# Register loads spread over the engines, one expert loaded earlier, extra expert blocks half split: a gated cross-attention and mixture-of-experts kernel

## The chip, the cores and the metric

One Trainium2 chip, all 8 of its cores. Each core computes one of the eight sequences of the batch, 512 tokens of 512 channels, with its own copy of the weights. The time of a run is that of the slowest core, in device microseconds.

## The reference, cut to what matters

The block is a gated cross-attention followed by a gated transformer block (attention with rotated keys, then a mixture of experts). Only the experts matter here. Every token `xf` (after a norm) goes through one shared expert and through the two routed experts, out of eight, that its gate prefers:

```python
def _experts(x_flat, Wg, Wu, Wd):
    g = silu(einsum('nc,eci->nei', x_flat, Wg))
    u = einsum('nc,eci->nei', x_flat, Wu)
    return einsum('nei,eic->nec', g * u, Wd)
shared = mean(_experts(xf, sWg, sWu, sWd), axis=1)
topk_p, topk_i = top_k(softmax(xf @ Wgate + expert_bias), 2)
comb = sum(one_hot(topk_i, 8) * (topk_p / sum(topk_p))[..., None], axis=1)
routed = einsum('ne,nec->nc', comb, _experts(xf, Wg, Wu, Wd))
```

The result is `x + tanh(g_ffn) * (y + shared + routed)` per token, `y` being what the norm of the experts was taken of. 512 channels go in, an expert has 256 inner channels, and all values are float32.

## The kernel before, in words

Each engine has one instruction stream, written out by hand; semaphores order the streams against each other. The two attentions fill the first 265 us of the trace. What follows is the stage that the change touches.

**Products of float32.** TensorE has two ways to them here. A value can be split in a main part (ScalarE copies it to a rounded format, `float32r`) and a rest (VectorE subtracts the main part from the value); three single-pass products, main with main, rest with main, main with rest, then stand for one (`TERMS`, line 38). Or the unsplit float32 values go in, and TensorE makes four passes of them, which the trace shows as two records for one product.

**Shared expert and routing (lines 1665 to 1689).** TensorE computes the shared expert for all 512 tokens with split values (`wide`, line 1572), the gate's logits (`logits`), and the shared down products (`down`, line 1589, four of them, of 128 tokens each). Between them VectorE (lines 1106 to 1182) picks the two experts of each token and counts ranks. Tokens of one expert are put into blocks of 128 rows, called slots: eight first slots, one for each expert, and up to seven extra ones for experts with over 128 tokens, 15 in all (`SLOTS`), whether they are filled or not. A product with one-hot rows (`rows_and_shares`, line 1609) turns this into row numbers (`row_at`, line 1175) and shares for each slot. `over_from` (line 1182) holds, for each extra slot, at which column of `raws` its expert's weights start.

**The slots.** GpSimd gathers the 128 rows of a slot from memory with an indirect DMA (`gather`, line 536) two slots ahead. TensorE turns them (`turn_rows`, line 1619), ScalarE copies them to `pT` (`s_main_of`, line 771), VectorE makes the rest (`rest_of_rows`, line 1185), and TensorE multiplies with the gate and up weights in two halves of the channels (`gate_up`, line 1626). ScalarE makes the silu (line 779), VectorE the product with up (`s_hidden_of`, line 1190), TensorE turns it (`turn_hidden`, line 1645), ScalarE copies it (`sh_main_of`, line 786), and TensorE makes the down product, unsplit (`s_down`, line 1654). VectorE scales it by the shares into one of two buffers (`take_rows`, line 1196), and GpSimd adds the buffer to the output rows in memory, by an indirect DMA with an add (`scatter`, line 545). A scatter waits for the scatter before it, and a take for the scatter two before it.

For the first eight slots the weights are split too: ScalarE makes their main part in two halves (`s_gu_mains`, line 759), VectorE the rest (`rest_of_gu`, line 1097), into one of two buffers `expert_w`. The seven extra slots take unsplit rows (`pT_whole`) and unsplit weights, which TensorE finds at `starts`: seven registers loaded from `over_from`, one after the other, at line 1692, after the first rows are turned and before the first gate product. Each load is a read of the number, a computation on registers and a check of its bounds.

**The order in the loop.** In step i of the loop at line 1693 TensorE makes the first half of slot i, turns the hidden part of slot i-1 and the rows of slot i+1, makes the second half of slot i and the down product of slot i-1. ScalarE (line 811): silu of i-1, weights of i+1, hidden copy of i-1, rows of i+1. VectorE (line 1221): hidden of i-1, first half of the weights' rest of i+1, take of i-2, second half, rest of the rows of i+1. Ahead of its loop VectorE has four base sums (`x_tok` plus the gated `y`, line 1212), the additions of the shared expert (`shared_sum`), the rest of the rows of slot 0 and of the weights of slot 1.

**The loads of the experts (lines 311 to 327).** All eight raw experts lie side by side in `raws`, 1.5 MB each, on top of buffers of the attentions. SyncE issues expert 4 early, experts 0 to 3 once the scores of the second attention are done, expert 5 after the fourth shared down product, expert 6 after the rows for the gathers are stored in memory, expert 7 after the base sums. Expert 5's place overlaps `prob[:, 0]`, the probabilities of the second attention, which later holds the silu and hidden values of the shared expert (line 135). The store of the rows is issued by ScalarE (line 805); GpSimd waits for it before the first gather.

## Time and profile before

| what | value |
|---|---|
| median of 3 runs | 412.92 us (412.52 to 414.8) |
| the profiled execution: its own time | 415.0 us |
| its span on the slowest core (core 4) | 413.3 us |
| spans of the other cores | 408.9 to 412.0 us |
| mean granted TensorE clock of core 4 | 0.974 |
| busy share: TensorE, VectorE, ScalarE, GpSimd | 88%, 52%, 37%, 39% |
| moved by DMA, whole span | 36.38 MB, mean 88 GB/s |

Spans and timelines are those of core 4, and times in them count from its first instruction. The own time of the execution is what a run reports; it holds 1.7 us more than the span. A matmul's end in the trace is modelled and holds the drain behind its last column, so back-to-back products are better read from start to start. A timeline row gives the start, the time that the group covers, engine and line, operation, the tiles written and read with their shape, a count, and in brackets how long the engine stood idle before and what ended that.

### The profile page before, as it was taken

To read this page: it belongs to the slowest core of one execution; us is meant where nothing else is said; L and a number is where in the kernel's file an instruction comes from. 1 tells how busy PE (TensorE), PEld (TensorE's weight loads), DVE (VectorE), ACT (ScalarE), POOL (GpSimd) and SP (SyncE) were. 2 spreads that over 40 slices of the span, in tenths; PEclk is the share of its full clock that TensorE was granted. 3 is DMA by queue.
4 is the path that set the end of the run, shared out by engine and by line. 5 is a ranking of instruction groups with operands and counts; after the bars stand their busy time and mean duration, and the time that the engine had idled before them with its cause. 6 is when DMAs were issued, how large, how long until landed. Compare 5 with 4: busy or idle time off the path is not lost.

```text
span 413.3 us, 6852 instructions; the slowest of 8 cores (408.9 to 413.3 us)
## 1 busy us (share of the span) xinstructions
PE 363.6 (88%) x2793; PEld 225.2 (54%) x2793; DVE 215.4 (52%) x410; ACT 152.0 (37%) x235; POOL 160.2 (39%) x176
## 2 busy tenths in 40 slices
PE   2689999999999688999999999899938999999930
PEld 1466674343445576776555555568716776455410
DVE  1375664697733854554355555663892885211210
ACT  1446234566655114112344534254103664122100
POOL 1245760016185117217244743463030454444321
PEclk9999999999999999999999999999986999999995
DMA  7980230001100000002640000298259935555432
GB/s 140 304 286 12 76 103 2 1 2 49 56 2 0 0 2 1 2 2 73 189 149 2 2 3 0 71 326 270 75 139 317 280 56 99 102 96 85 65 47 40
DMA packets 13887, 36.38 MB, mean 88 GB/s; under 512 B 1312, under 2 KB 1312, under 8 KB 12960
## 3 DMA queue, kind: packets, MB, share of 16 engines
q1 hardware_dynamic: 8864, 25.18, 19.9%
q0 software_dynamic: 3600, 8.14, 11.2%
q10 hardware_dynamic: 1392, 2.62, 1.7%
q8 instruction: 22, 0.36, 0.4%
q14 instruction: 9, 0.07, 0.1%
HBM read 29.39 MB, written 6.55 MB: 87 GB/s over the span
## 4 chain that ended last, share of the span: by engine, by line
PE 55%; DMA 23%; DVE 6%; issue 5%; POOL 5%; ACT 3%; SPq 0%; POOLq 0%; DVEq 0%; ACTq 0%
DMA out<-sums,row_at 17%; PE banks L53 15%; PE banks L1288 11%; PE banks L1296 8%; PE banks L1383 6%; PE banks L1370 5%; PE banks L1392 4%; DMA prob<-in_W_k 3%; DMA v<-rows_of_y,row_at 3%; PE banks L1640 1%; PE banks L1300 1%; POOL arena L359 1%; ACT prob L656 1%; POOL prob L468 1%; DVE neg_max L884 1%
## 5 line engine op out<-in xcount | busy, mean ns | idle before, releaser
L884 DVE TENSOR_REDUCE neg_max<-banks 128x1 f32<-128x512 f32 (+3 forms) x128 | 69.0, 585 | 41.8 <-PE banks L1300 26.9
L656 ACT ACTIVATE prob<-banks 128x1024 f32<-128x1024 f32 (+3 forms) x64 | 54.3, 862 | 66.1 <-PE banks L1288 65.9
L1296 PE MATMUL banks<-qk 32*128 32x512 f32 (+2 forms) x384 | 60.2, 395 | 0.2
L1288 PE MATMUL banks<-qk 32*128 32x512 f32 (+2 forms) x384 | 50.4, 392 | 3.5 <-DVE neg_max L884 1.6
L1288 PEld LDWEIGHTS banks<-qk 32*128 32x128 f32 x384 | 27.7, 183 | 37.2 <-issue 20.1
L551 POOL DMA_INDIRECT out<-sums,row_at x15 | 24.8, 1656 | 46.8 <-DMA out<-sums,row_at 41.2
L53 PE MATMUL banks<-xT,arena 128*128 128x512 f32 (+1 forms) x180 | 41.2, 382 | 1.8 <-ACT v L586 1.1
L1296 PEld LDWEIGHTS banks<-qk 32*128 32x128 f32 x384 | 33.5, 183 | 6.1 <-DVE neg_max L884 3.6
L53 PEld LDWEIGHTS banks<-xT,arena 128*128 128x128 f32 x180 | 31.4, 188 | 9.2 <-ACT v L586 1.9
L1640 PE MATMUL banks<-arena 128*128 128x512 f32 x96 | 30.4, 458 | 4.3 <-DVE arena L1103 4.3
L468 POOL TENSOR_SCALAR_AFFINE_SELECT prob<-prob 128x256 f32<-128x256 f32 x32 | 14.4, 455 | 41.9 <-ACT prob L656 41.8
L541 POOL DMA_INDIRECT v<-rows_of_y,row_at x15 | 16.2, 1078 | 36.1 <-DVE share L1177 17.3
L1383 PE MATMUL banks<-prob,ones 128*32 128x512 f32 (+3 forms) x256 | 28.8, 522 | 0.9 <-POOL prob L468 0.9
L1370 PE MATMUL banks<-prob,v 128*32 128x512 f32 (+3 forms) x256 | 28.9, 524 | 0.4 <-POOL prob L468 0.4
L1661 PE MATMUL banks<-raws,v 128*128 128x512 f32 (+1 forms) x60 | 28.3, 594 | 0.6 <-ACT v L791 0.6
L1630 PE MATMUL banks<-raws,spare 128*128 x56 | 26.3, 593 | 0.0
L1392 PE MATMUL banks<-arena,oT 128*128 128x512 f32 x96 | 23.6, 398 | 2.9 <-DVE oT L929 2.9
L909 DVE RECIPROCAL o_norm<-sums 128x128 f32<-128x128 f32 (+1 forms) x18 | 21.8, 1210 | 7.4 <-ACT sums L685 7.4
L1640 PEld LDWEIGHTS banks<-arena 128*128 128x128 f32 x96 | 19.2, 208 | 10.8 <-issue 7.1
L387 POOL TENSOR_TENSOR o_norm<-sums,o_norm 128x512 f32<-128x512 f32 x6 | 7.9, 1310 | 41.2 <-DVE o_norm L909 41.2
L1194 DVE TENSOR_TENSOR o_norm<-banks,o_norm 128x256 f32<-128x256 f32 x15 | 6.4, 424 | 32.1 <-ACT o_norm L784 32.1
L1392 PEld LDWEIGHTS banks<-arena,oT 128*128 128x128 f32 x96 | 17.6, 188 | 9.9 <-DVE oT L929 3.7
(213 smaller groups left out, 631.2 us busy)
## 6 DMA issues: line engine op xcount, KB each, us to landing
raws<-in_experts SPq DMA_DIRECT2D x8, 1536.0 KB, 17.7
stage<-in_Wq SPq DMA_DIRECT2D x2, 1024.0 KB, 5.6
stage<-in_ctx SPq DMA_DIRECT2D x2, 512.0 KB, 7.0
prob<-in_W_k SPq DMA_DIRECT2D x2, 512.0 KB, 13.4
x_tok<-in_x SPq DMA_DIRECT2D x1, 1024.0 KB, 15.6
stage<-in_W_q SPq DMA_DIRECT2D x2, 512.0 KB, 19.1
v<-in_W_v SPq DMA_DIRECT2D x1, 1024.0 KB, 19.6
stage<-in_W_proj SPq DMA_DIRECT2D x1, 1024.0 KB, 19.1
```

Of the source, the lines that this page charges most:

```text
L53: last = pe.matmul(out, stationary(a, k), moving(b, k), start=(n == 0), stop=(n == 3 * len(chunks) - 1))
L551: nc.gpsimd.indirect_dma_start(out, bass.IndirectOffsetOnAxis(row_at[:, slot:slot + 1], 0), row_out[i % 2], None, compute_op=ALU.add).then ...
L656: nc.scalar.activation(prob[:, k % 2, 2 * p:2 * p + 2, q0:], banks[:, 2 * p:2 * p + 2, at:at + T - q0], ACT.Exp, scale=(D2 if causal else ...
L884: nc.vector.tensor_reduce(neg_max_of[:, h:h + 1, t], bank[at][:, 0:(t + 1) * P if causal else T], AX_X, ALU.max, negate=True).then_inc(s.m ...
L1288: return pe.matmul(to, *terms[n], start=(n == 0), stop=(n == len(terms) - 1))
L1296: return pe.matmul(to[:, 0:width], *terms[n], start=(n == 0), stop=(n == len(terms) - 1 and not causal), skip_group_check=causal)
L1370: last = pe.matmul(bank[PV_BANK][head(h), first:], v[:, k, c:c + HD], prob[:, place % 2, h, first:], start=(place == 0), stop=(place == TT ...
L1383: last = pe.matmul(bank[SUM_BANK][head(h), first:], ones[:], prob[:, place % 2, h, first:], start=(place == 0), stop=(place == TT - 1), sk ...
L1392: product = pe.matmul(bank[out_bank[t]], oT[:, a_, g, t * P:(t + 1) * P], w[:, b_, g, :], start=(g == 0 and n == 0), stop=(g == G - 1 and ...
L1630: last = pe.matmul(bank[i % 2], pT_whole[i % 2][:, k], raws[:, bass.ds(starts[i - E], WE)][:, 2 * k * I:2 * (k + 1) * I], start=(k == 0), ...
L1640: last = pe.matmul(bank[i % 2], pT[i % 2][:, a_, k], w_[:, b_, 2 * k * I:2 * (k + 1) * I], start=(k == 0 and n == 0), stop=(k == KC - 1 an ...
L1661: last = pe.matmul(bank[6 + i % 2], sT[i % 2][:, j], raw[:, GU + j * C:GU + (j + 1) * C], start=(j == 0), stop=(j == IC - 1))
```

## The change

The register loads are taken apart. TensorE loads three of its seven ahead of the first turning, two behind it, and two behind the first gate products. ScalarE and VectorE now load the same seven numbers too, ScalarE in step 2 of its loop, VectorE in step 3.

In the extra slots the first half of the channels is now split: ScalarE makes main parts of half of the gate and up weights (`half_main`) and of half of the rows, VectorE their rests (`half_rest`, `rest_of_half`), and TensorE makes three single-pass products for each of two chunks. The second half stays unsplit, four passes. TensorE now waits for the rests of an extra slot.

The product that gives the row numbers moves from behind the second to behind the first shared down product. Two of the four base sums move to the front of VectorE's routing work. Silu and hidden values of the shared expert get a buffer of their own, so expert 5 can be loaded once the probabilities of the second attention have been used.

```diff
@@ buffers
-    sb("below_spare", [P, 14336])
+    sb("below_shared", [P, 12288])
+    shared_parts = sb("shared_parts", [P, 2, IC, T])
-    silu, hidden = prob[:, 0, 0:IC], prob[:, 0, IC:2 * IC]
+    silu, hidden = shared_parts[:, 0], shared_parts[:, 1]
-    pT_whole = [spare[:, n * C:(n + 1) * C].rearrange("p (k c) -> p k c", k=KC) for n in range(2)]
+    pT_half = [view(14336 + 1536 * n, (2, KC // 2, P)) for n in range(2)]
+    pT_whole = [spare[:, 512 * (n + 1):512 * (n + 1) + 2 * P].rearrange("p (k c) -> p k c", k=KC // 2) for n in range(2)]
@@ SyncE
-        sp.wait_ge(down_sum, TT)
+        sp.wait_ge(b.pv_done, G)
+        sp.wait_ge(b.sum_done, TT * G)
         load_raw(5)
@@ ScalarE
+        def half_main(i, at):
+            w = expert_w[(i + 1) % 2]
+            act.wait_ge(s_gu_sum, SEEN + i - 1)
+            nc.scalar.activation(w[:, 0, 0:GU // 2], raws[:, bass.ds(at, WE)][:, 0:GU // 2],
+                                 ACT.Copy).then_inc(s_gu_main, 1)
...
-            to = pT[i % 2][:, 0] if i < E else pT_whole[i % 2]
-            nc.scalar.activation(to, tiles_of(2 + i % 2), ACT.Copy).then_inc(s_main, 1)
+            if i < E:
+                nc.scalar.activation(pT[i % 2][:, 0], tiles_of(2 + i % 2), ACT.Copy).then_inc(s_main, 1)
+            else:
+                nc.scalar.activation(pT_whole[i % 2], tiles_of(2 + i % 2)[:, 2:KC], ACT.Copy)
+                nc.scalar.activation(pT_half[i % 2][:, 0], tiles_of(2 + i % 2)[:, 0:2], ACT.Copy).then_inc(s_main, 1)
...
             if i:
                 s_silu_of(i - 1)
+            if i == 2:
+                act.wait_ge(over_ready, SEEN + 1)
+                starts = [nc.scalar.value_load(over_from[0:1, n:n + 1], min_val=0, max_val=(E - 1) * WE)
+                          for n in range(E - 1)]
             if i and i + 1 < E:
                 s_gu_mains(i + 1, raw_of(ORDER[i + 1]))
+            elif E <= i + 1 < SLOTS:
+                half_main(i + 1, starts[i + 1 - E])
@@ VectorE
+        def base(t):
+            nc.vector.scalar_tensor_tensor(out=x_tok[:, t], in0=y[:, t], scalar=tgf[:, 1:2], in1=x_tok[:, t],
+                                           op0=ALU.mult, op1=ALU.add).then_inc(base_ready, 1)
+        base(0)
+        base(1)
         picks = [0]
...
+        def half_rest(i, at):
+            w = expert_w[(i + 1) % 2]
+            dve.wait_ge(s_gu_main, SEEN + E + i + 1)
+            nc.vector.tensor_tensor(w[:, 1, 0:GU // 2], raws[:, bass.ds(at, WE)][:, 0:GU // 2],
+                                    w[:, 0, 0:GU // 2].bitcast(F32), ALU.subtract).then_inc(s_gu_rest, 1)
+        def rest_of_half(i):
+            dve.wait_ge(s_main, SEEN + i + 1)
+            nc.vector.tensor_tensor(pT_half[i % 2][:, 1], tiles_of(2 + i % 2)[:, 0:2],
+                                    pT_half[i % 2][:, 0].bitcast(F32), ALU.subtract).then_inc(s_rest, 1)
...
-        for t in range(TT):
-            nc.vector.scalar_tensor_tensor(out=x_tok[:, t], in0=y[:, t], scalar=tgf[:, 1:2], in1=x_tok[:, t],
-                                           op0=ALU.mult, op1=ALU.add).then_inc(base_ready, 1)
+        for t in range(2, TT):
+            base(t)
...
             if i:
                 s_hidden_of(i - 1)
+            if i == 3:
+                starts = [nc.vector.value_load(over_from[0:1, n:n + 1], min_val=0, max_val=(E - 1) * WE)
+                          for n in range(E - 1)]
             if i and i + 1 < E:
                 rest_of_gu(i + 1, raw_of(ORDER[i + 1]), (0,))
+            elif E <= i + 1 < SLOTS:
+                half_rest(i + 1, starts[i + 1 - E])
             if i >= 2:
                 take_rows(i - 2)
...
             if i + 1 < E:
                 rest_of_rows(i + 1)
+            elif i + 1 < SLOTS:
+                rest_of_half(i + 1)
@@ TensorE
+            if i >= E and part == 0:
+                pe.wait_ge(s_gu_rest, SEEN + E + i + 1)
+                for k in range(2):
+                    for n, (a_, b_) in enumerate(TERMS):
+                        pe.matmul(bank[i % 2], pT_half[i % 2][:, a_, k],
+                                  expert_w[(i + 1) % 2][:, b_, 2 * k * I:2 * (k + 1) * I],
+                                  start=(k == 0 and n == 0), stop=False)
+                return
             if i >= E:
-                for k in range(2 * part, 2 * part + 2):
-                    last = pe.matmul(bank[i % 2], pT_whole[i % 2][:, k],
+                for k in range(2, KC):
+                    last = pe.matmul(bank[i % 2], pT_whole[i % 2][:, k - 2],
...
         down(0)
+        rows_and_shares()
         down(1)
-        rows_and_shares()
         pe.wait_ge(hidden_done, 2)
         down(2)
         down(3)
+        def block_start(n):
+            return pe.value_load(over_from[0:1, n:n + 1], min_val=0, max_val=(E - 1) * WE)
+        pe.wait_ge(over_ready, SEEN + 1)
+        starts = [block_start(n) for n in range(3)]
         turn_rows(0)
-        pe.wait_ge(over_ready, SEEN + 1)
-        starts = [pe.value_load(over_from[0:1, n:n + 1], min_val=0, max_val=(E - 1) * WE) for n in range(E - 1)]
+        starts += [block_start(n) for n in range(3, 5)]
         for i in range(SLOTS + 1):
             if i < SLOTS:
-                if i < E:
-                    pe.wait_ge(s_rest, SEEN + i + 1)
-                else:
-                    pe.wait_ge(s_main, SEEN + i + 1)
+                pe.wait_ge(s_rest, SEEN + i + 1)
...
                 gate_up(i, 0)
+            if i == 0:
+                starts += [block_start(n) for n in range(5, E - 1)]
```

## Rows read from the trace of the kernel before

**Rows 1.** Chain of waits from 320 us, in order: start, duration, what.
```profile
324.11 6.19 DMA out<-sums,row_at
...
331.10 6.16 DMA out<-sums,row_at
...
350.07 4.73 DMA out<-sums,row_at
...
405.12 1.55 POOL out L551
```

**Rows 2.** Timeline of GpSimd, 299 to 346 us.
```profile
300.02 1.32 POOL L541 DMA_INDIRECT v<-rows_of_y,row_at  x1 [17.28 <-DVE share L1177]
301.64 1.45 POOL L541 DMA_INDIRECT v<-rows_of_y,row_at  x1 [0.31 <-issue]
...
324.11 2.36 POOL L551 DMA_INDIRECT out<-sums,row_at  x1 [2.46 <-DVE sums L1202]
...
344.05 1.58 POOL L551 DMA_INDIRECT out<-sums,row_at  x1 [2.67 <-DMA out<-sums,row_at]
```

**Rows 3.** Timeline of TensorE, 296 to 320 us.
```profile
296.86 1.86 PE L1614 MATMUL banks<-spare,v 128*128 128x30 f32 x16
298.56 3.68 PE L1592 MATMUL banks<-sums,prob 128*128 128x512 f32 x8
304.47 0.66 PE L1623 MATMUL banks<-ident,v 128*128 128x128 f32 x4 [2.23 <-DMA v<-rows_of_y,row_at]
309.43 2.90 PE L1640 MATMUL banks<-arena 128*128 128x512 f32 x6 [4.31 <-DVE arena L1103]
313.39 1.11 PE L1623 MATMUL banks<-ident,v 128*128 128x128 f32 x4 [1.06 <-DMA v<-rows_of_y,row_at]
314.16 4.33 PE L1640 MATMUL banks<-arena 128*128 128x512 f32 x12
```

**Rows 4.** Timeline of VectorE, 284 to 326 us.
```profile
285.88 0.19 DVE L1107 TENSOR_TENSOR sums<-banks,ebias 128x32 f32<-128x32 f32 x1 [6.10 <-PE banks L1674]
...
295.18 0.35 DVE L1166 TENSOR_TENSOR spare<-spare,pick 128x60 f32<-128x60 f32 x2
...
305.79 0.69 DVE L1187 TENSOR_TENSOR arena<-banks,arena 128x512 fp32r<-128x512 f32 x1 [0.71 <-ACT arena L777]
...
308.67 1.41 DVE L1209 SCALAR_TENSOR_TENSOR x_tok<-banks,tgf,x_tok 128x512 f32<-128x512 f32 x2
...
321.94 1.23 DVE L1103 TENSOR_TENSOR arena<-raws,arena 128x1024 fp32r<-128x1024 f32 x1 [0.18 <-ACT arena L769]
323.08 0.75 DVE L1202 TENSOR_SCALAR sums<-banks,share 128x512 f32<-128x512 f32 x1
323.74 1.22 DVE L1103 TENSOR_TENSOR arena<-raws,arena 128x1024 fp32r<-128x1024 f32 x1
```

**Rows 5.** Windows of 1 us: length, busy of five engines, granted clock, DMA.
```profile
307.00:308.00 1.00, 0.00 (x0) 0.00 (x0) 1.00 (x2) 0.00 (x0) 0.00 (x0) 0.50 0.98 186
...
317.00:318.00 1.00, 1.00 (x6) 0.83 (x5) 0.42 (x1) 0.90 (x2) 0.00 (x0) 0.98 1.05 406
```

**Rows 6.** Timeline of SyncE's DMA queue, 255 to 316 us.
```profile
262.12 9.70 SPq L312 DMA_DIRECT2D raws<-in_experts  x4
...
302.27 4.19 SPq L312 DMA_DIRECT2D raws<-in_experts  x3
```

**Rows 7.** Timeline of ScalarE's queue, 287 to 289 us: the store of the rows.
```profile
287.51 0.39 ACTq L805 DMA_DIRECT2D rows_of_y<-prob  x1
```

**Rows 8.** Timeline of TensorE: products of a first slot and of an extra slot.
```profile
334.36 1.64 PE L1640 MATMUL banks<-arena 128*128 128x512 f32 x6
...
365.75 1.88 PE L1630 MATMUL banks<-raws,spare 128*128 x4
```

**Rows 9.** ScalarE by line, 316 to 346 us: busy us, mean ns, idle before.
```profile
L769 ACT ACTIVATE arena<-raws 128x1024 fp32r<-128x1024 f32 x12 | 12.0, 1049 | 0.0
L777 ACT ACTIVATE arena<-banks 128x512 fp32r<-128x512 f32 x6 | 3.6, 599 | 0.7 <-PE banks L1623 0.5
```

More of the change, by code:

```diff
@@ L1626, in gate_up @@
         def gate_up(i, part):
+            if i >= E and part == 0:
[6 more added lines that the diff above has]
+                return
             if i >= E:
-                for k in range(2 * part, 2 * part + 2):
-                    last = pe.matmul(bank[i % 2], pT_whole[i % 2][:, k],
+                for k in range(2, KC):
+                    last = pe.matmul(bank[i % 2], pT_whole[i % 2][:, k - 2],
                                      raws[:, bass.ds(starts[i - E], WE)][:, 2 * k * I:2 * (k + 1) * I],
-                                     start=(k == 0), stop=(k == KC - 1))
-                if part:
-                    last.then_inc(s_gu_sum, 1)
+                                     start=False, stop=(k == KC - 1))
+                last.then_inc(s_gu_sum, 1)
                 return
```

## The prediction

> **What bounds the kernel now.** The chain of waits is read first, in order of time. From 324.11 on it is a ladder: each of the fifteen scatters that add finished rows to the output leaves when the one before has landed. The second leaves at 331.10, the fifth at 350.07, the last at 405.12 [rows 1], and the end, 413.3, comes 8.2 after that. TensorE has no piece in the chain there. So two things fix the end: when the ladder starts, and its step. From the fifth to the fifteenth scatter the step is (405.12 - 350.07) / 10 = 5.5 us; the three steps from the second to the fifth are 6.3 each.
>
> What starts the ladder is seen next, on the timelines of GpSimd and TensorE. The first gather leaves at 300.02 and is used at 304.47, 4.45 later; the second leaves at 301.64 and is used at 313.39, 11.75 later [rows 2, 3]. Between them TensorE turns the first rows (0.66 us) and stands still for 4.3 us until 309.43 [rows 3], although VectorE had the last operand of that product at 305.79 + 0.69 = 306.48 [rows 4]. In the program seven register loads lie between. By 307 TensorE's granted clock is 0.50 of full, the 1.2 GHz level, after 0.66 us of work since 302.2; at 317, with products running unbroken since 314.2, it is back at the 2.4 GHz level [rows 3, 5]. The eighteen products of the first slot and a half take from 309.43 to 318.49 [rows 3].
>
> **The change, part by part.** Times are those of the profiled execution (span 413.3 us, own time 415.0).
>
> *Rank products ahead of three of the shared products.* They need VectorE's rows, ready at 295.18 + 0.35 = 295.53 [rows 4], and take 1.86: they end near 297.45 instead of 298.72. Row numbers and the first gather come 1.25 us earlier, at 298.75. TensorE waits 0.4 us for them, so the shared products end at 302.65 instead of 302.24 [rows 3].
>
> *Register loads of TensorE.* Seven cost 4.3 us of standstill, or 4.96 if they began with the turning at 304.47: 0.61 to 0.71 each; I take 0.65 [rows 3]. Three now stand before the turning. Wholly hidden under the products, they let it start when the gather lands (298.75 + 4.45 = 303.2); wholly serial, at 302.65 + 1.95 = 304.6. I take 304.0. Two more (1.3) lie under the 2.0 that ScalarE and VectorE need from turned to split rows (304.47 to 306.48), the last two under six running products; without that cover each pair costs 1.3. The first product starts at 304.0 + 2.1 = 306.1, 3.3 earlier.
>
> *Expert 5 early.* Its load no longer waits for the shared products, after which three loads leave together at 302.27; SyncE issues it at 262.12 + 9.70 = 271.8, behind four others [rows 6]. Expert 6 then waits only for the stored rows, some 10 us earlier than now, and expert 7 for the base sums. So the second gather (now at 300.4) meets about one load instead of three. Ends: 4.45, as the first gather, and 11.75, as now. I take a third of the difference, 6.9, so 307.3. The price is 1.5 MB more beside the store of the rows, whose landing gates the gathers; that store leaves at 287.51, 11 us ahead of the first gather [rows 7].
>
> *Two base sums early.* They go where VectorE waits 6.1 us for the logits [rows 4]: nothing, and nobody waits for what is queued behind them. The other buffer for silu and hidden costs nothing.
>
> *Slots 0 and 1.* With the clock at full (six products take 1.64 with their drain, which overlaps what follows; I take 1.4 [rows 8]): first half to 307.5, turning to 308.0, second half to 309.4. Late next is VectorE: now it is at weight rests and shared sums until 308.67 + 1.41 = 310.08, 3.6 after its first rows [rows 4]; so until 309.6, and 0.69 of rows to 310.3. The next half ends at 311.8 instead of 318.49, 6.7 earlier. With the clock low throughout, eighteen products cost up to 3.3 more.
>
> *Register loads of ScalarE and VectorE, seven each.* No row shows one on these engines. The nearest is TensorE's, 0.61 to 0.71; the bounds are 0 (all in idle time) and 0.71; I take 0.65, 4.55 for seven. ScalarE's stand in front of the weight mains of slot 3. VectorE's rest of these, at 321.94, stands before the first take at 323.08 [rows 4], so that take moves from 323.08 - 6.7 = 316.4 to 320.9, and the first scatter to 321.9. ScalarE's mains began one piece, 1.05 [rows 9], before 321.94, at 320.9; now at 320.9 - 6.7 + 4.55 = 318.75. Two mains (2.1), two copies and the silu of slot 2 follow (three pieces of at most 0.60, two of them half as wide: 1.4 [rows 9]), until 322.2. VectorE's loads then run to 326.8, one rest (1.2) and the take (0.75) to 328.7: **second scatter at 329.0**, against 331.10. The first has landed by then, so this is on the path.
>
> *The ladder after it.* Thirteen steps take 74.0 now; at 5.5 each they would take 71.5. Of the 2.5 over, three experts' loads beside the first scatters are one cause, GpSimd held up by VectorE (rival C) another; I take half back: 72.8. The end is 329.0 + 72.8 + 8.2 = 410.0.
>
> *The extra blocks.* In each, two f32 products (four records, 1.88 with their drain) become six single-pass ones (1.64): TensorE saves 0.24, 1.7 us in seven blocks [rows 8]. I count nothing: the ladder's step hides it; if scatters became cheaper, it would show. Added are 1.05 on ScalarE and 1.2 and 0.4 on VectorE, which have room under a step of 5.5; the added wait for split rows lies behind two such groups of f32 products, over 3 us.
>
> **Sum.** 413.3 - 3.3 = 410.0 of span; 411.7 against the profiled run's own 415.0. That run lies 2.1 above the median, 412.92, so the median becomes 409.6. Under 0.5% is about what measuring this kernel can't tell from no change; the bounds are 410.9 and 415.0.
>
> **Rivals.** *A. The new loads cost ScalarE and VectorE nothing.* For it: both idle in each slot. Against: TensorE's seven are a plain standstill. Then the first scatter leaves near 317.4, lands as the second take is ready, and fourteen steps of 5.6 and 8.2 follow: 404.0, a median of 403.6.
>
> The Trainium skill, "Runtime: NRT & Kernel Launch", section "Instruction fetch mechanics", puts a register load at about 200 ns. By that (an estimate) fourteen loads would cost 2.8 us in place of 9.1, and the time would come near rival A's. The standstill of TensorE in this trace says three times as much for each, and the sum goes by it.
>
> *B. The clock falls all the same.* For it: TensorE still has gaps of 1 to 2 us between 302.7 and 306.1. Against: the standstill before the fall was longer, and the work after it now comes sooner. At the low level through slots 0 and 1 it costs up to 3.3, and the gain is gone: 412.9. A second gather that lands as late as now does the same.
>
> *C. VectorE holds up the scatters: slower.* The scatter at 324.11 took GpSimd 2.36 us; VectorE was in a rest of weights from 323.74 to 324.96. The scatter at 344.05, with no rest under way, took 1.58 [rows 2, 4]. So a rest under way costs 0.78, and could cost its whole 1.22. Today no extra block has such a rest; the change puts one in each of seven. At 0.78 each (5.4 in all) the result is 415.0, at 1.22 418.1: it decides from 0.78, in every block. Against it: in the ladder's order a take, which reads PSUM, ends just as a scatter starts, and the rest comes after the next silu, behind the scatter's start.
>
> The Trainium skill, "SBUF — State Buffer", section "Who interferes with whom", has an instruction of VectorE with two SBUF inputs and GpSimd's SBUF reads shut each other out for a whole instruction, whichever comes first. The two rows agree with it, and by it rival C holds wherever the rest comes first.
>
> *D. The loads were not what slowed the early scatters.* Then the 2.5 stays: 409.6 + 1.2 = 410.8, inside the forecast's own range.
>
> **Chances.** Forecast 0.45, D 0.05, A 0.13, B 0.27, C 0.10. Faster by over 0.5%: the forecast, most of D and all of A less 0.03, 0.60; within: that 0.03 and most of B, 0.29; slower: C and a rest of B, 0.11. The range takes in B's 412.9 with a little more and goes down nearly to A: 404.5 to 413.8.
>
> **What would show it.** Right: the standstill before the first gate product is gone; the second gather is used within 8 us; ScalarE idles some 4.5 us after the silu of slot 1, VectorE before the take of slot 1; the second scatter leaves at 327 to 331; steps of 5.5 to 5.7 follow. A shows as no such idle time, B as a granted clock of 0.50 after 307, C as scatters of over 2 us on GpSimd among the extra blocks. The forecast is wrong if the ladder's step moves, or if later scatters wait for their takes rather than for the scatter before.

## The result, and the profile after

The changed kernel takes 417.0 us (median of 20 runs), against 415.8 for the kernel before on the same chips. Some runs show a lower granted clock on several cores and take longer; the ratios here leave them out, and this one is 1.0051, 95% interval 1.0032 to 1.0070. It is slower by half a per cent, where 0.8% faster was forecast (409.6 against the 412.92 then known). The profiled execution took 417.33; its slowest core is core 1, with a span of 415.6, and the eight spans have a mean of 412.3 (410.9 before).

The chain of waits of core 1 (start, duration, what) answers to [rows 1]:

```profile
300.52 9.65 DMA v<-rows_of_y,row_at
310.21 1.11 PE banks L1667 x4
...
317.50 0.39 ACT o_norm L797
...
321.53 1.07 ACT arena L772
...
331.98 5.96 DMA out<-sums,row_at
...
407.65 1.55 POOL out L554
```

The ladder is there, but from 331.98 on, later than the 331.10 of before, and its thirteen steps take 407.65 - 331.98 = 75.7 where they took 74.0. Ahead of it the second gather is in the chain for 9.65 us. TensorE's timeline (as [rows 3]) shows the same from the other side:

```profile
295.70 1.94 PE L1658 MATMUL banks<-spare,v 128*128 128x30 f32 x16 [0.36 <-DVE spare L1192]
...
304.39 0.66 PE L1667 MATMUL banks<-ident,v 128*128 128x128 f32 x4 [1.52 <-DMA v<-rows_of_y,row_at]
306.46 2.27 PE L1691 MATMUL banks<-arena 128*128 128x512 f32 x6 [1.41 <-DVE arena L1225]
310.21 1.11 PE L1667 MATMUL banks<-ident,v 128*128 128x128 f32 x4 [1.48 <-DMA v<-rows_of_y,row_at]
310.98 4.45 PE L1691 MATMUL banks<-arena 128*128 128x512 f32 x12
```

The first gate product starts at 306.46, 3.0 earlier than in [rows 3]; the wait for the register loads is gone. The second rows are turned at 310.21, and the next twelve products are slow. Windows of 1 us on core 1 (columns as in [rows 5]) show why they are slow: the granted clock is at 0.50 again, the 1.2 GHz level. They also show that the DMA engines are full while the second gather is under way:

```profile
303.00:304.00 1.00, 0.00 (x0) 0.00 (x0) 0.00 (x0) 0.00 (x0) 0.00 (x0) 1.00 0.96 244
310.00:311.00 1.00, 0.79 (x5) 0.79 (x5) 0.00 (x0) 0.00 (x0) 0.00 (x0) 0.50 1.05 408
315.00:316.00 1.00, 1.00 (x9) 0.88 (x8) 0.71 (x1) 1.00 (x2) 0.00 (x0) 1.00 0.01 4
```

The new loads are seen as idle time. ScalarE's timeline, step 2 of its loop:

```profile
317.50 0.39 ACT L797 ACTIVATE o_norm<-banks 128x256 f32<-128x256 f32 x1 [0.54 <-PE banks L1691]
321.53 2.01 ACT L772 ACTIVATE arena<-raws 128x1024 fp32r<-128x1024 f32 x2 [3.64 <-issue]
```

VectorE's, steps 2 and 3, around the first two takes (L1240; as [rows 4]):

```profile
322.62 1.22 DVE L1129 TENSOR_TENSOR arena<-raws,arena 128x1024 fp32r<-128x1024 f32 x1 [4.04 <-ACT arena L772]
323.76 0.74 DVE L1240 TENSOR_SCALAR sums<-banks,share 128x512 f32<-128x512 f32 x1
324.43 1.22 DVE L1129 TENSOR_TENSOR arena<-raws,arena 128x1024 fp32r<-128x1024 f32 x1
...
329.81 1.23 DVE L1129 TENSOR_TENSOR arena<-raws,arena 128x1024 fp32r<-128x1024 f32 x1 [3.23 <-issue]
330.95 0.75 DVE L1240 TENSOR_SCALAR sums<-banks,share 128x512 f32<-128x512 f32 x1
```

"issue" means that the engine waited for nothing but its own queue. VectorE stood 4.04 us for ScalarE's weights, which ScalarE's loads had held up, and then 3.23 us for its own loads. GpSimd's timeline (as [rows 2]) has the scatters:

```profile
324.79 2.36 POOL L554 DMA_INDIRECT out<-sums,row_at  x1 [6.32 <-DVE sums L1240]
...
331.98 2.31 POOL L554 DMA_INDIRECT out<-sums,row_at  x1 [3.56 <-DVE sums L1240]
...
373.65 2.09 POOL L554 DMA_INDIRECT out<-sums,row_at  x1 [2.86 <-DMA out<-sums,row_at]
```

The second waited for VectorE and not for the first to land, and a rest of weights was under way as it started. The one at 373.65, among the extra blocks, waited for the landing as in the kernel before, but a rest was under way there too.

### The profile page after: what moved, and what is told of

Its sections match the earlier page's. It is cut to its first block, busy times and chain, and to the rows that moved or that the text cites. A ratio compares the mean times of both kernels' runs of the same rounds, so it can differ in the third digit from the quotient of the medians.

```text
span 415.6 us, 6951 instructions; the slowest of 8 cores (406.9 to 415.6 us)
## 1 busy us (share of the span) xinstructions
PE 362.4 (87%) x2807; PEld 227.1 (55%) x2807; DVE 227.3 (55%) x424; ACT 159.0 (38%) x249; POOL 163.0 (39%) x176
## 4 chain that ended last, share of the span: by engine, by line
PE 53%; DMA 21%; DVE 8%; issue 6%; POOL 5%; ACT 3%; DVEq 1%; ACTq 1%; SPq 0%; POOLq 0%
DMA out<-sums,row_at 16%; PE banks L53 14%; PE banks L1332 11%; PE banks L1340 8%; PE banks L1427 6%; PE banks L1414 5%; PE banks L1436 4%; DMA prob<-in_W_k 3%; DMA v<-rows_of_y,row_at 2%; PE banks L1691 1%; PE banks L1344 1%; POOL arena L362 1%; ACT prob L659 1%; POOL prob L471 1%; DVE neg_max L903 1%
## 5 line engine op out<-in xcount | busy, mean ns | idle before, releaser
L554 POOL DMA_INDIRECT out<-sums,row_at x15 | 26.7, 1782 | 51.2 <-DMA out<-sums,row_at 38.3
L1691 PE MATMUL banks<-arena 128*128 128x512 f32 x96 | 29.3, 445 | 3.6 <-DVE arena L1225 3.6
L544 POOL DMA_INDIRECT v<-rows_of_y,row_at x15 | 16.5, 1097 | 31.2 <-DVE share L1203 15.3
L928 DVE RECIPROCAL o_norm<-sums 128x128 f32<-128x128 f32 (+1 forms) x18 | 21.8, 1211 | 7.4 <-ACT sums L688 7.4
L1129 DVE TENSOR_TENSOR arena<-raws,arena 128x1024 fp32r<-128x1024 f32 x16 | 19.3, 1219 | 8.8 <-ACT arena L772 5.6
L1340 PE MATMUL banks<-arena,ctxT 32*128 32x256 f32 (+2 forms) x192 | 22.1, 320 | 0.0
```

Of the source, the lines that this page charges most:

```text
L554: nc.gpsimd.indirect_dma_start(out, bass.IndirectOffsetOnAxis(row_at[:, slot:slot + 1], 0), row_out[i % 2], None, compute_op=ALU.add).then ...
L928: last = nc.vector.reciprocal(o_norm[:, at], sum_out[:, at])
L1340: return pe.matmul(to[:, 0:width], *terms[n], start=(n == 0), stop=(n == len(terms) - 1 and not causal), skip_group_check=causal)
L1691: last = pe.matmul(bank[i % 2], pT[i % 2][:, a_, k], w_[:, b_, 2 * k * I:2 * (k + 1) * I], start=(k == 0 and n == 0), stop=(k == KC - 1 an ...
```

## The experiments

One table holds the runs. Each time is the mean over the eight cores of the start in that core's timeline of the profiled execution; the ladder runs from the second scatter to the last; the ratio is to the kernel before, with its 95% interval. Gathers start up to 1.7 us apart from one kernel to the next with nothing changed ahead of them (296.0 in e8, 297.7 in e3), so the column "between" (second scatter less first gather) says more than a start. The runs were taken on several chips, each beside the kernel before on the same chip; e1 and e11 rest on three runs each.

| kernel | first gather | second rows turned | first scatter | second scatter | between | ladder | ratio |
|---|---|---|---|---|---|---|---|
| before | 298.9 | 311.0 | 321.4 | 329.0 | 30.1 | 73.7 | 1 |
| after | 296.9 | 307.4 | 321.5 | 328.6 | 31.7 | 75.7 | 1.0051 (1.0032 to 1.0070) |
| e1 no half split | 297.0 | 307.2 | 317.3 | 323.7 | 26.7 | 73.1 | 0.9894 (0.9845 to 0.9944) |
| e2 half split alone | 298.8 | 311.1 | 324.8 | 332.0 | 33.2 | 75.7 | 1.0149 (1.0113 to 1.0184) |
| e3 both engines' loads late | 297.7 | 308.1 | 318.1 | 324.5 | 26.8 | 74.7 | 1.0003 (0.9968 to 1.0038) |
| e4 rest from one input | 297.4 | 307.9 | 322.2 | 329.4 | 32.0 | 76.0 | 1.0065 (1.0039 to 1.0090) |
| e5 ScalarE's loads late | 296.5 | 306.9 | 317.1 | 326.5 | 30.0 | 75.7 | 1.0013 (0.9991 to 1.0035) |
| e6 VectorE's loads late | 296.6 | 306.9 | 320.8 | 327.2 | 30.6 | 75.0 | 1.0026 (0.9999 to 1.0054) |
| e7 e1, expert 5 late | 296.4 | 304.2 | 317.8 | 327.1 | 30.7 | 72.7 | 0.9993 (0.9969 to 1.0017) |
| e8 e1, clock kept | 296.0 | 306.7 | 316.4 | 322.8 | 26.8 | 72.8 | 0.9868 (0.9839 to 0.9896) |
| e9 e1, TensorE as before | 298.0 | 310.9 | 320.9 | 327.2 | 29.2 | 72.7 | 0.9976 (0.9960 to 0.9993) |
| e10 e8, all base sums early | 297.0 | 309.6 | 318.9 | 325.3 | 28.3 | 72.8 | 0.9935 (0.9918 to 0.9951) |
| e11 e8, take first | 297.2 | 308.1 | 317.5 | 323.4 | 26.2 | 73.0 | 0.9868 (0.9846 to 0.9889) |
| e12 e10 with e11 | 296.7 | 309.1 | 318.1 | 324.1 | 27.4 | 73.0 | 0.9905 (0.9886 to 0.9924) |
| e13 e1, expert 7 held | 296.8 | 306.1 | 317.5 | 323.8 | 27.0 | 73.2 | 0.9893 (0.9872 to 0.9915) |
| e14 e1, 6 and 7 held | 297.1 | 304.7 | 318.2 | 324.0 | 26.9 | 74.5 | 0.9906 (0.9888 to 0.9925) |
| e15 e14 with e8, e11 | 296.7 | 307.3 | 318.5 | 324.6 | 27.9 | 72.8 | 0.9944 (0.9924 to 0.9964) |
| e16 e3, rest behind take | 296.3 | 307.0 | 317.1 | 323.5 | 27.2 | 75.0 | 0.9920 (0.9898 to 0.9943) |

**e1, e2: the half split taken out, and alone.** e1 is the changed kernel with unsplit extra blocks; e2 the kernel before with the split ones.

```diff
-                half_main(i + 1, starts[i + 1 - E])
-                half_rest(i + 1, starts[i + 1 - E])
...
+                    last = pe.matmul(bank[i % 2], pT_whole[i % 2][:, k],
```

> The changed kernel with its extra blocks as they were before: unsplit, and so without the seven register loads of ScalarE and VectorE. Times of the second scatter are means over the eight cores; they are 329.0 us before and 328.6 after the change. Theory L (the loads stand on the path to the first two takes and eat what the earlier start gives): without them the second scatter waits only for the first to land, and leaves near 324.5; the ladder of thirteen steps goes back to 73.7 from 75.7; the time is 417.0 - 4.1 - 2.0 = 410.9, about 1.2% under the kernel before. Rival S (the earlier start is worth nothing, since the second gather or the clock holds the slots up anyway): the second scatter stays within 1 us of 328.6, and the time is that of before, 415 to 416. Rival K (the ladder is longer because its scatters meet other DMA traffic earlier, not because of VectorE): the ladder stays at 75 or over.

> The kernel before with nothing but the half split of the extra blocks, its loads of ScalarE and VectorE at the places that the change gives them. Theory L: ScalarE's seven loads (3.7 us) and VectorE's (5.2) come on top of the old start; the second scatter leaves 3 to 6 us later than 329.0, the ladder is 1 to 2 longer than 73.7, and the time is 420 to 424. Rival S: the loads lie in time that is idle anyway, the second scatter stays at 329 to 330, and only the ladder is longer: 417. Rival H (the half split takes work off TensorE, and the ladder gains by it): the ladder is under 73.7.

Theory L holds in both. Without the split the second scatter leaves 4.9 us earlier and the ladder is 2.6 shorter; alone, the split moves that scatter 3.0 later and adds 2.0 to the ladder. Rivals S, K and H fall. GpSimd's timeline of e1, core 3, shows the first two scatters: the second waits for the landing of the first, no longer for VectorE.

```profile
320.99 2.36 POOL L553 DMA_INDIRECT out<-sums,row_at  x1 [3.06 <-DVE sums L1211]
...
327.38 1.59 POOL L553 DMA_INDIRECT out<-sums,row_at  x1 [2.76 <-DMA out<-sums,row_at]
```

**e3, e5, e6: loads one per step, of both engines and of each.**

```diff
+            if E <= i + 2 < SLOTS:
+                at = nc.scalar.value_load(over_from[0:1, i + 2 - E:i + 3 - E], min_val=0, max_val=(E - 1) * WE)
```

> The changed kernel with the seven loads of ScalarE and of VectorE taken apart: each engine loads one number at the end of the step before the one that uses it, among the extra blocks. Theory L: the second scatter leaves near 324.5, as without the half split, and the ladder keeps what the half split costs it, 74.5 to 75.7, so 412 to 413.5. Rival S: the second scatter stays near 328.6 and the time near 417. Rival M (a load costs the same wherever it stands, since each step of an extra block waits for ScalarE and VectorE): the ladder grows by up to 7 loads of 0.7, to about 80, and the time is 417 or more.

> The changed kernel with ScalarE's loads alone taken apart, one at the end of each step before the one that uses it; VectorE's seven stay ahead of its take of slot 1. Theory P (the path to the first scatter runs through ScalarE's seven, 3.7 us; behind them the second take waits for VectorE's seven, 5.2): first scatter near 317.5 in place of 321.5, second near 324.9 (328.6 less 3.7, as a mean over the cores), where both loads late gave 324.5. The second scatter still meets a rest of weights (2.31 us on GpSimd). Time 413.5. Rival V (VectorE's seven are the ones that count): the second scatter stays within 1 us of 328.6.

> The mirror image: VectorE's loads alone taken apart, ScalarE's seven stay ahead of its weights of slot 3. Theory P: the first scatter stays at 321.5, and the second follows when the first has landed, 6.4 later, at 327.9 in place of 328.6, with 1.59 us on GpSimd in place of 2.31; the ladder is 0.7 shorter for that: time 415.5. Rival V: the second scatter comes 3 us or more earlier, and the time is 413 or less.

In e3 the second scatter leaves at 324.5, as forecast: fourteen loads ahead of the first takes cost 5 us ("between" 31.7 and 26.8), and one load per extra block adds nothing to the ladder (74.7, against 75.7). Its runs lie between 411 and 417, so its ratio says little; the trace says where the time is. e16 has the same late loads and runs of 410 to 414, and is 0.8% under the kernel before; by "between" and ladder together e3 and e16 are alike, 101.5 and 102.2, against 103.8 before and 107.4 after the change. In e5 the first scatter is back at 317.1, but the second leaves at 326.5 and not at the 324.9 of theory P: VectorE's loads then stand alone on its path: VectorE is idle for 4.71 us ahead of the second take on core 3, and for 4.7 to 4.8 on every core. In e6 theory P's numbers hold (scatters at 320.8 and 327.2, each 0.7 ahead of them). Neither engine's loads alone are "the ones that count": ScalarE's set the first scatter, VectorE's the second.

**e4, e16: the rest of the weights and GpSimd.**

```diff
-            nc.vector.tensor_tensor(w[:, 1, 0:GU // 2], raws[:, bass.ds(at, WE)][:, 0:GU // 2],
-                                    w[:, 0, 0:GU // 2].bitcast(F32), ALU.subtract).then_inc(s_gu_rest, 1)
+            nc.vector.tensor_scalar(w[:, 1, 0:GU // 2], raws[:, bass.ds(at, WE)][:, 0:GU // 2], 0.0, None,
+                                    ALU.mult).then_inc(s_gu_rest, 1)
```

> The changed kernel with VectorE's rest of the weights of the extra blocks made from one input in SBUF (the raw weights times zero) instead of two; the rest of the weights is left out of the products. Theory C (a VectorE instruction with two inputs in SBUF under way keeps GpSimd from making the descriptors of a scatter): among the extra blocks every scatter takes GpSimd 1.58 us again, where after the change some take 1.6 to 2.3 (0.5 us in all as a mean over cores); the second scatter, which meets a rest of a first block, still takes 2.31. The time falls by 0.5 to 1.5, to 415.5 to 416.5. Rival D (the number of bytes that VectorE moves slows GpSimd, or something else does): some scatters among the extra blocks still take 1.7 to 2.3.

```diff
-            elif E <= i + 1 < SLOTS:
-                half_rest(i + 1, at)
             if i >= 2:
                 take_rows(i - 2)
+            if E <= i + 1 < SLOTS:
+                half_rest(i + 1, at)
```

> The kernel with the half split and with both engines' loads late (second scatter 324.5, ladder 74.7, descriptor times of scatters 2 to 14 summing to 21.6 us against 20.5 without the half split), and with VectorE's rest of the weights of an extra block behind the take in its step instead of ahead of it. A take and the scatter before it are set free by the same landing, so ahead of the take a rest is often under way as the scatter starts. Theory C: the sum goes back to 20.5 to 20.8 and the ladder to 73.5 to 74.0. Rival U (the rest, later now, holds up TensorE's products of the next block, and takes come late): the ladder stays at 74.5 or grows. The extra microsecond of the seventh step stays in either case.

Both expectations missed. e4, whose products lack the rest of the weights in the extra blocks, takes 0.69 us for its instruction instead of 1.23, so it seldom meets a scatter; where it did, the scatter was mostly held all the same (1.67 to 1.99 us, five times of six). So two inputs in SBUF are not the condition, and the time did not move. In e16 the sum of descriptor times went up, from 21.6 to 22.2, and the ladder is 75.0, the number of rival U by another way: take and scatter are set free by the same landing, the rest follows the take, and in twelve cases it came 0.02 to 0.03 ahead of the scatter and cost it 1.06 us. In sixteen others as close the scatter kept its 1.58, and the rest took 1.27 to 1.29 instead of 1.22. VectorE and GpSimd in e16, core 4 (two timelines):

```profile
368.73 1.22 DVE L1215 TENSOR_TENSOR arena<-raws,arena 128x1024 fp32r<-128x1024 f32 x1
```

```profile
368.76 2.64 POOL L554 DMA_INDIRECT out<-sums,row_at  x1 [2.79 <-DMA out<-sums,row_at]
```

**e7: expert 5 late.** (Its expectation names 324.2 for the second scatter of e1; the mean is 323.7.)

```diff
-        sp.wait_ge(b.pv_done, G)
-        sp.wait_ge(b.sum_done, TT * G)
+        sp.wait_ge(down_sum, TT)
         load_raw(5)
```

> The changed kernel without the half split (the second scatter left at 324.2 there, and the ratio to the kernel before was 0.989), and with expert 5 loaded where the kernel before loads it, behind the fourth shared down product. Theory G (the second gather is late because loads of experts share the DMA engines with it, so the early load is worth something): the second gather is used 2 to 4 us later than with the early load, the second scatter leaves at 325.5 to 327.5, ratio 0.992 to 0.997. Rival N (loads of 6 and 7 run beside the second gather as before, and the early load of 5 is worth nothing): within 0.5 us of 324.2, ratio 0.989.

The second scatter is 3.4 later, as theory G has it, and the ratio, 0.9993, lies above its 0.992 to 0.997; its reason did not come. The gathers are *faster* without the early load: the second rows are turned at 304.2 instead of 307.2. What is late is behind them. GpSimd's timeline, core 4:

```profile
315.73 0.95 POOL L542 DMA_INDIRECT v<-rows_of_y,row_at  x1 [10.01 <-DMA out<-x_tok]
316.98 1.64 POOL L552 DMA_INDIRECT out<-sums,row_at  x1 [0.30 <-issue]
...
326.62 1.59 POOL L552 DMA_INDIRECT out<-sums,row_at  x1 [6.70 <-DMA out<-sums,row_at]
```

The stores of the base rows, which must land before any scatter, the fifth gather and the first scatter now share the engines with three experts. On seven of eight cores the first scatter leaves 0.3 us behind GpSimd's work for the fifth gather, which had waited for these stores.

**e8, e9: the clock, and TensorE's loads.** e8 adds products that nobody reads, in TensorE's idle stretches, two of the three groups behind a wait of their own; e9 puts its loads and the product of the row numbers back.

```diff
+        pe.wait_ge(s_gu_rest, SEEN + 1)
+        keep_clock(bank[3], 8, expert_w[1][:, 0, 0:T])
         turn_rows(0)
...
+        pe.wait_ge(rank_read, SEEN + 1)
+        keep_clock(bank[0], 5, expert_w[1][:, 0, 0:T])
...
+                keep_clock(bank[3], 6, expert_w[1][:, 0, 0:T])
```

> The changed kernel without the half split, with nineteen products that nobody reads in TensorE's three idle stretches around the first rows: 8 ahead of their turning, 5 behind it, 6 behind the first gate products. Theory Q (the clock falls in the gaps between the first rows' turning and the second gather, and costs the next eighteen products up to 3 us): the granted clock stays at 1.00 from 303 to 315 on all cores, the eighteen products of the first slot and a half take 6 us or less from the first to the end of the second half where that took 7 to 9, the first scatter comes 1 to 2.5 us earlier, ratio 0.983 to 0.987. Rival W (the second gather's landing is what the slots wait for, and the clock costs little): scatters within 0.5 us of the kernel without these products, ratio 0.989. Rival X (the products stand in the way of the real ones): scatters later by up to 2.

> The changed kernel without the half split, and with TensorE's part as it was: the product that gives the row numbers behind the second shared down product, and all seven register loads behind the first turning. Without the half split the second scatter left at 323.7 as a mean over the cores, the ratio to the kernel before was 0.989. Theory Z (the seven loads stand between the first turned rows and the first gate product, and the clock falls in that gap): the first gather leaves 1.2 us later, the first gate product 3 later, the first scatter 2 to 4 later, ratio 0.994 to 0.998. Rival E (the early load of expert 5 makes the whole gain, and TensorE's part is worth nothing): scatters within 1 us, ratio 0.989 to 0.991.

The clock of e8 stays at 1.00 from 303 to 315 on all eight cores (windows of core 4, as above):

```profile
303.00:304.00 1.00, 1.00 (x5) 0.52 (x3) 0.45 (x1) 0.52 (x1) 0.84 (x1) 1.00 0.56 119
310.00:311.00 1.00, 1.00 (x5) 0.82 (x6) 0.42 (x1) 1.00 (x2) 0.00 (x0) 1.00 1.09 397
```

Yet "between" is 26.8 as in e1 (26.7), and the two ratios lie in each other's intervals, as rival W has it. That does not show that the clock costs nothing, for two reasons. In e1 the clock was low for more than 1.5 us behind the second turning on one core alone, core 3; that core takes 17.7 us from there to the second scatter, the seven others 15.9 to 16.4. And the extra products stand in the way, as rival X has it: on six cores of e8 the second turning waits for no gather, it follows these products, and as a mean it comes 10.7 behind the first gather instead of 10.2. What is gained behind it (16.1 to the second scatter instead of 16.5) is lost ahead of it.

e9 agrees with theory Z: spreading TensorE's loads and moving the row numbers is worth 0.8%, give or take 0.5, without the half split.

**e10 to e15: moving transfers and order.**

```diff
+        for t in range(TT):
+            base(t)
...
+            if i == 2:
+                take_rows(0)
             if i and i + 1 < E:
                 rest_of_gu(i + 1, raw_of(ORDER[i + 1]), (0,))
...
+        sp.wait_ge(picked_in[1], 16)
         load_raw(7)
```

> The changed kernel without the half split and with the nineteen products that keep the clock (ratio 0.987, first scatter at 316.4, second at 322.8), and with all four base sums ahead of the routing and all four additions of the shared expert ahead of the rest of the first rows, so that expert 7 and the stores of the base rows start earlier. Theory T (the first scatters wait for traffic: the stores of the base rows must have landed, and the gathers share the engines with the last experts): the stores land 2 to 4 us earlier, first scatter up to 1 us earlier, ratio 0.984 to 0.987. Rival G (an expert that loads earlier falls on the first two gathers): the first rows are turned 1 to 3 us later, first scatter later by as much, ratio 0.988 to 0.994.

> The same kernel (without the half split, with the products that keep the clock; ratio 0.987, scatters at 316.4 and 322.8) with VectorE's first take ahead of the rest of weights that it stood behind, and GpSimd's wait for the stored base rows behind the fifth gather instead of ahead of it. Theory O (order alone holds the first scatter: the down product of slot 0 ends near 314, its take comes 1.2 us later than it could): first scatter 1.0 to 1.5 us earlier, all behind it by as much, ratio 0.983 to 0.985. Rival T (the stored base rows land only near 314 to 315): less than 0.5 us.

> Both of these edits together: base sums and shared additions early, first take ahead of its rest of weights. Under theories T and O the gains add: first scatter 1.5 to 2.5 us before 316.4, ratio 0.980 to 0.984. If the earlier expert falls on the gathers (rival G), no better than the first take alone.

> The changed kernel without the half split (gathers issued at 297.0 and 298.6, first rows turned at 302.4, second at 307.2, first scatter 317.3, second 323.7, as means over the cores; ratio 0.989), with the load of expert 7 held until the second gather has landed. Theory J (expert 7's 1.5 MB beside the gathers is what makes the second one land 8.6 us after its issue): it is used within 6 us, second rows turned near 305, first scatter 1 to 2 us earlier, ratio 0.984 to 0.987. Rival Y (expert 6, or the number of rows, makes it late): less than 0.5 us in all of these. Rival T (the load, put off, falls on the stores of the base rows or on the first scatters): rows turned earlier, the first scatter not, ratio 0.989 or over.

> The same with experts 6 and 7 both held until the second gather has landed. Theory J2 (both loads delay the gathers): first rows turned near 300.7, 3.7 after the issue, as in the kernel with expert 5 late; second near 303.5. If the stores of the base rows then wait for 3 MB of loads (rival T), the first scatter is no earlier than 316.5 and the second meets the loads: ratio 0.988 to 0.994. If not: first scatter near 314, ratio 0.980 to 0.984.

> Both loads held, with the products that keep the clock and VectorE's first take ahead of its rest of weights (ratio 0.987 without holding the loads). Under theory J2 without rival T: ratio 0.976 to 0.981. Under rival T: 0.985 to 0.990.

Expert 7 earlier (e10) delays the gathers: rival G. Held back, alone (e13) or with expert 6 (e14), it leaves them free: the second gather lands 4.3 and 3.9 us after its issue instead of 8.5 in e1 (means of the cores on which the trace has the landing), so theories J and J2 are right about the gathers. TensorE, in its own order, turns the second rows at 306.1 and 304.7, and the first scatter comes no earlier (317.5, 318.2). GpSimd of e14, core 6:

```profile
319.14 0.95 POOL L544 DMA_INDIRECT v<-rows_of_y,row_at  x1 [10.92 <-DMA out<-x_tok]
320.39 2.55 POOL L554 DMA_INDIRECT out<-sums,row_at  x1 [0.30 <-issue]
```

That is rival T: what is taken off the gathers falls on the stores of the base rows, on all eight cores of e14 and on four of e13. e12 adds nothing to e11, as rival G has it. e15 is slower than either forecast for it: on seven of its cores the first scatter itself waits for these stores. No order tried brought the first scatter nearer to the first gather than 20.3 us, as in e1. The first take ahead of its rest (e11, which also has the fifth gather ahead of the wait for the stores) shortens "between" by 0.6, far from the 1.0 to 1.5 of theory O, and not the time. The fastest kernels are e8 and e11, 1.3% under the kernel before; that e8 beats e1 is within the intervals.

## Why the prediction was wrong

Its steps against core 1, in us; the forecast's end was 410.0, the measured one 415.6:

| step | forecast | measured |
|---|---|---|
| first gather | 298.75 | 298.93 |
| first gate product | 306.1 | 306.46 |
| second gather used | 307.3 | 310.21 |
| end of the first eighteen products | 311.8 | 310.98 + 4.45 = 315.4 |
| first take, first scatter | 320.9, 321.9 | 323.76, 324.79 |
| second scatter | 329.0 | 331.98 |
| ladder | 72.8 | 75.7 |
| last scatter to the end | 8.2 | 7.9 |

Two terms failed, and they make the whole miss: 3.0 at the second scatter and 2.9 on the ladder, less 0.3 at the end. This sets the slowest core after the change against the slowest before it, and these are different cores. By means over the eight cores the second scatter came 0.4 earlier where 2.1 were forecast, and the ladder grew by 2.0 where it was to shrink by 1.2: misses of 1.7 and 3.2, so the ladder is the larger one.

**The second gather, 3.0.** "I take a third of the difference, 6.9" was mis-sized: 9.65 on core 1, 8.9 as a mean. The gather was to meet about one load and met two, those of experts 6 and 7, which SyncE issues at 295.8 to 301.6 on core 1. Expert 6 was to leave some 10 us earlier than the 302.27 of before; it left at 295.8, because it waits for the store of the rows, and beside the early expert 5 that store took 8.3 us to land on core 1 (5.6 to 8.6 on the eight cores); it took 4.3 to 5.0 before, and 4.3 to 4.9 in e7, without the early load. The forecast weighed what the store holds up among the gathers, and not that expert 6 stands behind it. With 7 held the second rows are used after 7.7, with both held after 6.0 (e13, e14). Core 4 was also a poor model here: in the kernel before only cores 4 and 6 waited for the second gather at all, on the other six TensorE came to these rows without waiting.

On core 1 the chain of waits runs from this gather to the second scatter without another wait for a transfer, so the lateness passes on. The step "clock at full" failed as well, as rival B has it. On cores 0, 1, 4 and 5 the clock is at 0.50 for 3 to 5 us behind the second turning, and from there to the second scatter they take 21.5 to 22.3 us; cores 2, 6 and 7, at full clock there, take 20.4 to 20.8. So by these cores the clock cost about 1.2 on core 1, where rival B had up to 3.3. It does not show in the sum, since other terms came cheaper, ScalarE's loads by 0.9: this stretch was forecast at 21.7 and took 21.8, by luck.

The picture behind the term was wrong too: without the half split the early expert 5 pays by clearing the engines for the base rows and the first scatters (e7), not by the second gather.

**The ladder, 2.9.** Half of it was to come back because three loads no longer stand beside the first scatters; without the half split the ladder got only 0.6 shorter (e1), half of the 1.2, so rival D was half right. The half split, priced at nothing there, made it 2.6 longer (after against e1). Of that 2.0 is the time that GpSimd takes for scatters 2 to 14 (22.45 against 20.47 as means of the sums), and 0.8 the seventh step; the other steps are 0.2 shorter. Rival C's mechanism is real, but not as it was priced: the seven new rests cost 0.6 in all, not 5.4, since only 21 of the 56 scatters beside them (the fifth to the eleventh of each core) met one under way, most of them near its end; the other 1.4 are at the second to the fourth scatter, which met rests of the first blocks' weights more often. That part is the loads' doing: with them late (e3) only 0.1 of it is left, though the new rests then cost 1.0.

**What held.** The register loads: ScalarE's seven stood 3.64 us, about 0.52 each; VectorE's 0.61 each (by the chain of waits 4.3 in all, from 325.5 to 329.8, the first 1.05 beside work still running); forecast 0.65. TensorE's loads and the row numbers came within 0.4 on core 1, which is partly chance, since starts differ by up to 1.7 from one execution to the next. Rival A falls: at their places the loads cost 5 us (e3). So the parts are: TensorE's part and expert 5 gain, the half split's loads eat the gain at the first two takes, and its rests and the seventh step make the result slower. The gains do not add: without TensorE's part 0.8% is lost (e9), without the early expert 1.0% (e7), and both together gave 1.1% (e1). The kernel before ran at medians of 413.8 to 415.8 beside these kernels, against the 412.92 that the forecast started from; that shifts its level by 1 to 3 us and not its sign.

The Trainium skill, "Runtime: NRT & Kernel Launch", section "Instruction fetch mechanics", has about 200 ns per register, for loads from HBM that the runtime puts in. The loads of this kernel read a number in SBUF and took 0.52 us on ScalarE and 0.61 on VectorE, so that price was not theirs. The Trainium skill, "DMA: Bandwidth & Descriptors", section "Latency and other measured facts", gives a floor of some 600 ns for a `tensor_load`; VectorE's 0.61 agrees with it, ScalarE's 0.52 lies under it.

## What to carry to other kernels

A register load stops an in-order engine for half a microsecond or more (0.52 and 0.61 us here): put one into each step that has room, never a row of them ahead of the step that starts a serial chain. When a load is moved earlier or held back, add up what the DMA engines must move before the first write that the chain needs; taking traffic off one transfer put it on the next here. In a chain of dependent scatters each scatter's own descriptor work is on the path, so what runs on VectorE in the instant it starts has a price, even where VectorE is half idle.

## What the runs showed of the hardware

**A VectorE instruction under way holds up a scatter's start, by almost exactly what is left of it.** In the changed kernel 67 of 120 scatters had no rest of weights beside them: 1.55 to 1.58 us each. Ten started before a rest did: 1.57 to 1.59. In the other 43 a rest was under way; VectorE and GpSimd, core 1:

```profile
373.06 1.23 DVE L1215 TENSOR_TENSOR arena<-raws,arena 128x1024 fp32r<-128x1024 f32 x1 [0.62 <-ACT arena L778]
```

The rest had 373.06 + 1.23 - 373.65 = 0.64 left as the scatter above started, and that scatter took 2.09, 0.51 more than 1.58. At 324.79 0.86 was left and 0.78 were lost, in e16 1.19 and 1.06: the loss is what is left less some 0.1. So what counts is a rest that is under way as the descriptor work starts; the ten that began later did not lengthen it. In e4 an instruction with one input held scatters as well, here even one that began inside a scatter's descriptor work (VectorE and GpSimd of core 0):

```profile
355.70 0.69 DVE L1215 TENSOR_SCALAR arena<-raws 128x1024 fp32r x1 [0.62 <-ACT arena L778]
```

```profile
354.50 1.99 POOL L554 DMA_INDIRECT out<-sums,row_at  x1 [2.76 <-DMA out<-sums,row_at]
```

The Trainium skill, "SBUF — State Buffer", section "Who interferes with whom", has both kinds: two inputs in SBUF shut out GpSimd's reads, and a tensor_scalar in a two-port mode shuts out GpSimd altogether; whoever issues first has the ports for the whole instruction. These rows agree that both kinds hold up a scatter; that e4's instruction was in such a mode is inferred from its 0.69 us, where the subtraction took 1.23. Who comes first does not decide in these rows: a rest that began inside a scatter's descriptor work took 1.21 to 1.29 us, as good as its usual time, and e4's instruction at 355.70, 1.20 into the scatter, took its usual 0.69 and cost the scatter 0.41.

**The seventh step.** On six of eight cores after the change the eighth scatter left 5.0 to 5.5 us after the seventh one's descriptors were made, where 3.9 to 4.5 is usual, and so it was on five of eight in e3 (4.9 to 5.5), on two in e16, on none in e1. One kind of transfer goes with such steps, that of instructions. Over all eighteen kernels and eight cores there are 1008 such stretches between the fifth and the twelfth scatter; 286 hold a transfer of instructions, and 64 of these are longer than 4.4 us. Of the 722 without one, four are, all in e4. Most of these transfers cost nothing: in e1 they lie in the sixth, seventh and eighth step of nearly every core, and no stretch there is over 4.4. Whether the transfer is the cause, and what decides when it costs, was not tried, and stays open.
